# Letting the order search of a causal attention kernel take two heads' transposed scores as one double set of two banks

## The chip, the cores and the metric

The kernel runs on one core of one Trainium2 chip. The metric is the device time of one launch in microseconds (us), given as the median of three runs. A core has a matrix engine (TensorE, PE in the profile), whose weight loads are shown apart as PEld; a vector engine (VectorE, DVE); a scalar engine (ScalarE, ACT); a third compute engine (GpSimd, POOL); and SyncE (SP), which here only issues transfers. Each engine runs its own instructions in the order in which they were written and waits on semaphores for the others. Matrix results land in PSUM, eight banks of 512 fp32 columns by 128 partitions.

## What is computed

One layer on a sequence of 2048 tokens of width 128 with 16 heads of 8: rotary causal attention, a residual and layer norm, then a 128x128 projection with simulated int4 weights plus bias and a low-rank part, a residual and layer norm.

```python
qkv = jnp.einsum('bsd,ed->bse', x, W_qkv)
q = _rope(q, positions)
k = _rope(k, positions)
scores = jnp.einsum('bhqd,bhkd->bhqk', q, k) / jnp.sqrt(jnp.float32(dk))
scores = jnp.where(causal[None, None, :, :], scores, -jnp.inf)
attn = jax.nn.softmax(scores, axis=-1)
out = jnp.einsum('bhqk,bhkd->bhqd', attn, v)
...
x = _layernorm(x + _L0_attn_ref(x, L0_attn_W_qkv, L0_attn_W_o), axis=-1)
x = _layernorm(x + _L0_ffn_ref(x, L0_ffn_kernel, L0_ffn_bias, L0_ffn_a, L0_ffn_b), axis=-1)
```

## The kernel before

**Tiling.** The heads are four groups of four (`g`), the queries four chunks of 512 (`c`), the keys 16 tiles of 128 (`j`). `TASKS` lists 17 tasks, one for each group and chunk, the last pair (group 3, chunk 1) cut into two halves of 256 queries (tasks 15 and 16). The scores are computed twice. An event `("A", n, unit)` of task `n` makes 128 queries by up to 512 keys for two heads (L1231, with mask products L1241 and L1245 on the diagonal) in two neighbouring banks, and VectorE takes the maxima of both banks with one instruction (L1052). When all maxima of a task are there, an event `M` turns them, and they are loaded into rows of `qS`, so that the second product already has the maximum subtracted.

An event `("S", n, j, i)` is the second, transposed product: 128 keys by up to 512 queries (`scores_t`, L1275). `score_sets` says which heads one event takes: while more than 256 queries are left, one head, so a key tile has four sets `i` = 0 to 3 of one matmul each; where 256 or fewer are left, two sets of two heads that share one bank. ScalarE takes the exponential of one set with one instruction (`exponentials`, L974) into `probs`, a ring of `PRING` = 4 key tiles. Where the tile is on the diagonal, GpSimd clears the part above it for all four heads at once (`mask_probs`, L881), after the tile's last set. An event `("PV", n, j)` multiplies the tile's four heads with the values and adds them up in one bank (`values`, L1289). The last `PV` of a task is followed by ScalarE's copy into `oT` (L983), the transposes of `O` (L1298) and two VectorE instructions (L1098, L1100). A finished chunk goes through `POST` 2 to 5, `RSTD`, `NORM` and `BIAS`: PE L1315 to L1321, VectorE statistics L1125 to L1140, and on GpSimd L853, L856 (the power that gives the reciprocal deviation) and L861.

**Halves of the array.** Heads with even number use partitions 0 to 63 of the array, odd ones 64 to 127 (`hl = h % 2`). `A` always fills both halves alike. An `S` of one head fills one half; two neighbouring ones with `i` even and odd run beside each other. `PV`, `M`, `O` and `POST` take the whole array, so half-array work and whole-array work exclude one another and each change between them is a seam.

**What sets the order.** All engines walk the same list `SCHEDULE`, each picking its own part of each event. That list comes from a beam search (`schedule`) when the kernel is built. A `Course` is one partial order with the times at which its engines and eight banks come free; `choices` lists what may come next, `take` books it, and the 200 courses with the least `idle()` are kept at each step. The search also gives out banks: `pair()` finds the two neighbouring banks that come free first, `single()` one bank, and `HELD[event]` keeps what an event got. At run time PE waits before each event for the last users of its banks (`banks_taken`). An `S` counts up `s_done` once, its exponential `exp_done` once, and `SET` gives its number.

## Time and profile before

| | us |
|---|---|
| timed runs | 442.55, 442.62, 444.23 |
| median | 442.62 |
| span of the profiled execution, first to last instruction | 440.4 |
| median less span | 2.2 |
| PE busy in that span | 415.8 (94%) |
| VectorE busy | 379.3 (86%) |
| ScalarE busy | 317.4 (72%) |
| GpSimd busy | 119.3 (27%) |

The profile is of one execution. The 2.2 us between its span and the median is the start and end of the launch together with the spread between executions. PE's busy time is the union of its matmuls, and the end of each is modelled, so a busy PE can still be one of whose halves stands idle.

### The profile page before, as it was taken

To read this page: it belongs to the slowest core of one execution; us is meant where nothing else is said; L and a number is where in the kernel's file an instruction comes from. 1 tells how busy PE (TensorE), PEld (TensorE's weight loads), DVE (VectorE), ACT (ScalarE), POOL (GpSimd) and SP (SyncE) were. 2 spreads that over 40 slices of the span, in tenths; PEclk is the share of its full clock that TensorE was granted. 3 is DMA by queue.
4 is the path that set the end of the run, shared out by engine and by line. 5 is a ranking of instruction groups with operands and counts; after the bars stand their busy time and mean duration, and the time that the engine had idled before them with its cause. 6 is when DMAs were issued, how large, how long until landed. Compare 5 with 4: busy or idle time off the path is not lost.

```text
span 440.4 us, 8586 instructions
## 1 busy us (share of the span) xinstructions
PE 415.8 (94%) x3246; PEld 205.3 (47%) x3246; DVE 379.3 (86%) x491; ACT 317.4 (72%) x643; POOL 119.3 (27%) x188
## 2 busy tenths in 40 slices
PE   5989899799999999999999999999999999999982
PEld 2546445344436353455443644444354454435651
DVE  2878799899999999999999999999987988585585
ACT  2454884386975687777888788878788878898760
POOL 8979602102113100223110322011003012225463
PEclk9999999799999999999999999999999999999996
DMA  7522322210000000022200022200000000000001
GB/s 241 177 97 90 111 81 71 56 30 3 2 0 2 4 1 3 1 80 63 61 3 0 2 66 77 60 3 0 2 1 2 1 3 2 3 25 2 1 26 48
DMA packets 12201, 16.58 MB, mean 38 GB/s; under 512 B 2444, under 2 KB 7324, under 8 KB 12160
## 3 DMA queue, kind: packets, MB, share of 16 engines
q1 hardware_dynamic: 11072, 15.75, 11.3%
q8 instruction: 26, 0.43, 0.4%
q0 software_dynamic: 1088, 0.28, 0.4%
q14 instruction: 15, 0.12, 0.1%
HBM read 10.37 MB, written 5.24 MB: 35 GB/s over the span
## 4 chain that ended last, share of the span: by engine, by line
PE 81%; DVE 8%; ACT 5%; issue 3%; POOL 1%; DMA 1%; POOLq 0%; DVEq 0%; ACTq 0%
PE ps L1289 28%; PE ps L1275 23%; PE ps L1231 17%; DVE pmax L1052 7%; ACT probs L974 4%; PE ps L1199 3%; PE ps L1298 2%; PE ps L1245 1%; PE ps L1241 1%; PE ps L1205 1%; PE ps L1255 1%; PE ps L1317 1%; POOL rstd L856 1%; PE ps L1215 1%; DMA wqkv_sb<-in_L_attn_W_qkv_dram 1%
## 5 line engine op out<-in xcount | busy, mean ns | idle before, releaser
L1052 DVE TENSOR_REDUCE pmax<-ps 128x2 f32<-128x1024 f32 (+3 forms) x273 | 319.2, 1216 | 34.5 <-PE ps L1231 18.7
L974 ACT ACTIVATE probs<-ps 128x512 f32<-128x512 f32 (+2 forms) x576 | 285.4, 583 | 78.1 <-PE ps L1275 76.6
L1275 PE MATMUL ps<-qS,kS 64*128 64x512 f32 (+3 forms) x664 | 163.8, 404 | 2.7 <-DVE pmax L1052 1.3
L1231 PE MATMUL ps<-kS,qS 64*128 64x512 f32 (+3 forms) x640 | 141.9, 414 | 5.5 <-DVE pmax L1052 2.4
L1289 PE MATMUL ps<-probs,vP 128*9 128x512 f32 (+3 forms) x1328 | 144.3, 520 | 0.2
L1275 PEld LDWEIGHTS ps<-qS,kS 64*128 64x128 f32 x664 | 84.5, 186 | 85.5 <-ACT probs L974 61.4
L1231 PEld LDWEIGHTS ps<-kS,qS 64*128 64x128 f32 x640 | 67.1, 185 | 59.8 <-DVE pmax L1052 28.6
L881 POOL TENSOR_SCALAR_AFFINE_SELECT probs<-probs 128x512 f32<-128x512 f32 x64 | 40.3, 635 | 109.7 <-ACT probs L974 109.6
L890 POOL DMA_DIRECT2D qS<-mrows x34 | 19.6, 578 | 167.6 <-DVE mrows L1072 167.4
L1289 PEld LDWEIGHTS ps<-probs,vP 128*9 128x9 f32 x1328 | 22.2, 89 | 42.2 <-issue 24.4
L1245 PEld LDWEIGHTS ps<-causal_x,ident_x 64*128 64x128 f32 x188 | 19.1, 186 | 0.0
L1245 PE MATMUL ps<-causal_x,ident_x 64*128 64x256 f32 (+1 forms) x188 | 18.8, 248 | 0.0
L1241 PEld LDWEIGHTS ps<-causal_x,ident_x 64*128 64x128 f32 x136 | 15.3, 185 | 1.2
L983 ACT COPY oT<-ps 128x512 f32<-128x512 f32 (+1 forms) x17 | 9.6, 566 | 6.2 <-PE ps L1289 6.1
L1241 PE MATMUL ps<-causal_x,ident_x 64*128 64x128 f32 (+1 forms) x136 | 13.0, 230 | 0.0
L1199 PE MATMUL ps<-xT,wT 128*128 128x512 f32 x16 | 9.8, 699 | 1.6 <-DVE xT L1013 0.9
L1298 PE MATMUL ps<-ident,oT 128*128 128x128 f32 x64 | 10.7, 287 | 0.6 <-ACT oT L983 0.6
L897 POOL TENSOR_TENSOR rot<-rot,cs 128x512 f32<-128x512 f32 x8 | 10.1, 1282 | 2.9 <-ACT rot L921 2.9
L856 POOL TENSOR_TENSOR rstd<-rstd,mhalf 128x4 f32<-128x4 f32 (+1 forms) x10 | 9.2, 924 | 0.8
L1298 PEld LDWEIGHTS ps<-ident,oT 128*128 128x128 f32 x64 | 6.7, 141 | 5.3 <-issue 2.8
L1199 PE MATMUL ps<-xT,wTs 128*128 128x512 f32 x16 | 9.1, 651 | 0.0
L1022 DVE TENSOR_TENSOR rot<-ps,cs 128x512 f32<-128x512 f32 x8 | 5.3, 687 | 3.5 <-PE ps L1199 3.4
(116 smaller groups left out, 196.1 us busy)
## 6 DMA issues: line engine op xcount, KB each, us to landing
qS<-q_parts SPq DMA_DIRECT2D x52, 64.0 KB
kS<-k_parts SPq DMA_DIRECT2D x52, 64.0 KB
cs<-rope_tables_dram SPq DMA_DIRECT2D x4, 512.0 KB, 6.5
q_parts<-qp SPq DMA_DIRECT2D x4, 512.0 KB, 2.9
k_parts<-kp SPq DMA_DIRECT2D x4, 512.0 KB, 2.8
x_sb<-in_L_attn_x_dram SPq DMA_DIRECT2D x4, 256.0 KB, 5.7
out_dram<-rot SPq DMA_DIRECT2D x2, 256.0 KB, 2.3
qS<-mrows POOLq DMA_DIRECT2D x30, 8.0 KB, 1.8
```

What stands on the lines that cost most here:

```text
L856: nc.gpsimd.tensor_tensor(rstd[i][:, first:end], rstd[i][:, first:end], mhalf[:, first:end], ALU.pow).then_inc(pool_post[n], 1)
L881: pool.affine_select(out=p, in_=p, compare_op=ALU.is_ge, fill=0.0, base=0, pattern=[[0, HG], [1, TOK]], channel_multiplier=-1).then_inc(ma ...
L890: pool.dma_start(qS[at:at + 2 * SHIFT_STEP + 1:2 * SHIFT_STEP, b, c, :, lo:hi].bitcast(fp32), mrows[0:count, n % 2, a, 0:w].bitcast(fp32)) ...
L974: nc.scalar.activation(probs[:, J % PRING, heads[0]:heads[-1] + 1:2, lo:hi], bank_of(("S", n, j, i))[:, 0:len(heads) * (hi - lo)].rearrang ...
L1052: nc.vector.tensor_reduce(dst, src, AX.X, ALU.max).then_inc(unit_free, 1)
L1199: nc.tensor.matmul(bank, weights, xT[:, c, :], start=True, stop=True).then_inc(bank_done[prep_bank_of((kind, c))[0]], 1)
L1231: last = nc.tensor.matmul(ps[:, HELD[e][hl], at:at + w], qS[rows, b, c, hp, ii * TOK:(ii + 1) * TOK], kS[rows, b, kk, hp, 0:w], start=i == ...
L1241: last = nc.tensor.matmul(ps[:, HELD[e][hl], at + lo:at + TOK], ident_x[rows, x, :], causal_x[rows, x, 0, lo:], start=False, stop=upper == 1)
L1245: last = nc.tensor.matmul(tiles[:, first:first + step // TOK + 1:step // TOK, lo:], ident_x[rows, x, :], causal_x[rows, x, :, lo:], start= ...
L1275: last = nc.tensor.matmul(bank_of(("S", n, j, i))[:, x * w:(x + 1) * w], kS[rows, b, j // TPC, hp, (j % TPC) * TOK:(j % TPC + 1) * TOK], q ...
L1289: last = nc.tensor.matmul(bank_of(("PV", n, 0))[VW * h:VW * h + VC, lo:hi], vP[:, j, HG * g + h, :], probs[:, J % PRING, h, lo:hi], start= ...
L1298: last = nc.tensor.transpose(bank_of(e)[:, t * TOK:(t + 1) * TOK], oT[:, n % 2, t * TOK:(t + 1) * TOK], ident[:, :])
```

## The change

The search gets one more choice. Where `i` is even and the tile has four sets (more than 256 queries left), it may take the sets `i` and `i + 1` together, as an event "SS" in a pair of neighbouring banks. Afterwards such an event is renamed `("S", n, j, i)`, with two banks in `HELD`, and `("S", n, j, i + 1)` does not exist. PE then computes the two heads into two banks with one wait ahead and one count of `s_done` behind; ScalarE takes one exponential of both banks (2 x 512 or 2 x 384 columns) with one wait and one count of `exp_done`. The two matmuls are those of before, one in each half of the array. The last set of a tile is now looked up in `LAST_SET`.

```diff
 def banks_of(e):
-    return 2 if e[0] == "A" else int(e[0] in ("S", "M", "L", "O", "POST") or (e[0] == "PV" and e[2] == 0))
+    return 2 if e[0] in ("A", "SS") else int(e[0] in ("S", "M", "L", "O", "POST") or (e[0] == "PV" and e[2] == 0))
...
+            if i % 2 == 0 and len(score_sets(n, j)) == HG:
+                ready = max(ready, self.pair()[0])
+                if ready < FAR:
+                    out.append((max(self.pe, ready, *self.began), ready, "SS", n, j, i))
...
-        elif kind == "S":
+        elif kind in ("S", "SS"):
             n, j, i = e
-            self.s += 1
-            sets = score_sets(n, j)
-            for h in sets[i]:
+            sets, more = score_sets(n, j), int(kind == "SS")
+            heads = [h for x in sets[i:i + 1 + more] for h in x]
+            for h in heads:
                 end = self.product(h % 2, left(n, j), ready)
-            self.act = max(self.act, end + self.TO_ACT) + 0.09 + len(sets[i]) * left(n, j) / 1200
+            self.act = max(self.act, end + self.TO_ACT) + 0.09 + len(heads) * left(n, j) / 1200
             self.give(self.act + self.TO_PE, self.took)
+            i += more
+            self.s += 1 + more
...
+        event = ("S", *event[1:]) if event[0] == "SS" else event
...
+        def heads_of(n, j, i):
+
+            return sum(score_sets(n, j)[i:i + len(HELD["S", n, j, i])], ())
...
-                heads = score_sets(n, j)[i]
+                heads, banks = heads_of(n, j, i), HELD["S", n, j, i]
+                src = unit_banks(("S", n, j, i))[:, :, 0:hi - lo] if len(banks) == 2 else \
+                    bank_of(("S", n, j, i))[:, 0:len(heads) * (hi - lo)].rearrange("p (h s) -> p h s", h=len(heads))
...
-                nc.scalar.activation(probs[:, J % PRING, heads[0]:heads[-1] + 1:2, lo:hi],
-                                     bank_of(("S", n, j, i))[:, 0:len(heads) * (hi - lo)].rearrange("p (h s) -> p h s", h=len(heads)), ACT.Exp,
+                nc.scalar.activation(probs[:, J % PRING, heads[0]:heads[-1] + 1:3 - len(banks), lo:hi], src, ACT.Exp,
                                      scale=float(DK) ** -0.5).then_inc(exp_done, 1)
...
-                for x, h in enumerate(score_sets(n, j)[i]):
+                banks = HELD["S", n, j, i]
+                for x, h in enumerate(heads_of(n, j, i)):
                     hp, hl = h // 2, h % 2
-                    rows = slice(HALF * hl, HALF * (hl + 1))
-                    last = nc.tensor.matmul(bank_of(("S", n, j, i))[:, x * w:(x + 1) * w], kS[rows, b, j // TPC, hp, (j % TPC) * TOK:(j % TPC + 1) * TOK],
+                    rows, (bank, at) = slice(HALF * hl, HALF * (hl + 1)), (banks[x], 0) if len(banks) == 2 else (banks[0], x * w)
+                    last = nc.tensor.matmul(ps[:, bank, at:at + w], kS[rows, b, j // TPC, hp, (j % TPC) * TOK:(j % TPC + 1) * TOK],
                                             qS[rows, b, c, hp, lo:hi], start=True, stop=True)
```

The order that the search finds has 26 such double sets, so 550 exponentials where there were 576. Six are in task 4, six in task 12, five in task 13, four in task 14, two in task 3, and one each in tasks 2, 6 and 9; all are 512 queries wide. All other work is the same in number and size. But the whole order is another one from about the 65th event on. Counted over the lists of both kernels, the stretches of half-array work (`A` and `S` in a row) were 164 and are 167, and the columns by which one half has more to do than the other within such a stretch, added up, were 43,264 and are 41,472.

The matmuls of PE where the double sets stand closest, in task 13 and at the beginning of task 14. The columns are the line, the operation, what is written and read, the size of the output, and how many in a row; a change of the line between L1275 or L1231 and any of the others is a seam. Before:

```order
L1289 MATMUL ps<-probs,vP 9x512 x4
L1319 MATMUL ps<-ident,rot 128x128 x4
L1275 MATMUL ps<-qS,kS 128x512
L1231 MATMUL ps<-kS,qS 128x512 x2
L1275 MATMUL ps<-qS,kS 128x512 x3
L1321 MATMUL ps<-ffn_q,rot 128x128 x4
L1275 MATMUL ps<-qS,kS 128x512 x4
L1289 MATMUL ps<-probs,vP 9x512 x4
L1231 MATMUL ps<-kS,qS 128x512 x2
L1275 MATMUL ps<-qS,kS 128x512 x2
L1289 MATMUL ps<-probs,vP 9x512 x4
```

The same place in the changed kernel, where L1275 is L1290, L1289 is L1304, L1231 is L1245, L1319 is L1334, L1321 is L1336 and L1255 is L1269:

```order
L1304 MATMUL ps<-probs,vP 9x512 x8
L1334 MATMUL ps<-ident,rot 128x128 x4
L1290 MATMUL ps<-qS,kS 128x512 x2
L1245 MATMUL ps<-kS,qS 128x512 x2
L1255 MATMUL ps<-causal_x,ident_x 128x128 x2
L1255 MATMUL ps<-causal_x,ident_x 128x64 x2
L1290 MATMUL ps<-qS,kS 128x512 x2
L1336 MATMUL ps<-ffn_q,rot 128x128 x4
L1290 MATMUL ps<-qS,kS 128x512 x6
L1304 MATMUL ps<-probs,vP 9x512 x4
L1269 MATMUL ps<-ident,nmax 4x128 x2
L1304 MATMUL ps<-probs,vP 9x512 x4
```

All ten transposed products of this stretch are now five double sets, one of them directly behind the L1334 transposes and three in a row behind L1336; the last maxima of the program (L1245) come earlier than before, and with them `M` of task 16 (L1269).

The last matmuls of PE before the transposes of `O` of task 16 (L1298). Before, behind the output product of chunk 0 (L1321), the four last `PV` stand in a row:

```order
L1319 MATMUL ps<-ident,rot 128x128 x4
L1315 MATMUL ps<-ident,on 128x128 x2
L1275 MATMUL ps<-qS,kS 128x256 x6
L1275 MATMUL ps<-qS,kS 128x128 x4
L1317 MATMUL ps<-wT,cs 128x128 x2
L1321 MATMUL ps<-ffn_q,rot 128x128 x4
L1289 MATMUL ps<-probs,vP 9x256 x12
L1289 MATMUL ps<-probs,vP 9x128 x4
L1298 MATMUL ps<-ident,oT 128x128 x2
```

After, from the same output product (L1336) on:

```order
L1336 MATMUL ps<-ffn_q,rot 128x128 x4
L1304 MATMUL ps<-probs,vP 9x256 x4
L1332 MATMUL ps<-wT,cs 128x128 x2
L1290 MATMUL ps<-qS,kS 128x256 x4
L1290 MATMUL ps<-qS,kS 128x128 x2
L1304 MATMUL ps<-probs,vP 9x256 x8
L1290 MATMUL ps<-qS,kS 128x128 x2
L1304 MATMUL ps<-probs,vP 9x256 x4
L1304 MATMUL ps<-probs,vP 9x128 x4
L1313 MATMUL ps<-ident,oT 128x128 x2
```

Three of the last five score sets now stand behind the output product, and the very last one (the second 128x128 x2) behind two of the four last `PV`.

GpSimd at the same place. Before, both last diagonal masks (L881) stand ahead of the two last-but-one deviations (L853 and L856), the first of them of task 15 (two tiles), the second of chunk 0 (four tiles):

```order
L881 AFFINE_SELECT probs<-probs 128x4x128 x2
L853 TENSOR_SCALAR rstd<-mv 128x2
L856 TENSOR_TENSOR rstd<-rstd,mhalf 128x2
L853 TENSOR_SCALAR rstd<-mv 128x4
L856 TENSOR_TENSOR rstd<-rstd,mhalf 128x4
L861 TENSOR_TENSOR cs<-cs,bias_sb 128x256
```

After, with L894 for L881, L866 for L853, L869 for L856 and L874 for L861:

```order
L894 AFFINE_SELECT probs<-probs 128x4x128
L866 TENSOR_SCALAR rstd<-mv 128x4
L869 TENSOR_TENSOR rstd<-rstd,mhalf 128x4
L894 AFFINE_SELECT probs<-probs 128x4x128
L866 TENSOR_SCALAR rstd<-mv 128x2
L869 TENSOR_TENSOR rstd<-rstd,mhalf 128x2
L874 TENSOR_TENSOR cs<-cs,bias_sb 128x256
```

The deviation of chunk 0 now stands between the two masks, and the last `PV` waits for the second one.

## Rows read from the trace of the kernel before

**Rows 1.** The page: span, and busy time of each engine.

```profile
span 440.4 us, 8586 instructions
PE 415.8 (94%) x3246; PEld 205.3 (47%) x3246; DVE 379.3 (86%) x491; ACT 317.4 (72%) x643; POOL 119.3 (27%) x188
```

**Rows 2.** Windows: stretch, length, busy time and count by engine, clock.

```profile
50.00:100.00 50.00, 46.66 (x341) 22.98 (x337) 46.44 (x46) 33.44 (x69) 8.51 (x13) 0.93 0.24 75
100.00:150.00 50.00, 48.79 (x392) 22.58 (x391) 47.80 (x53) 35.10 (x71) 9.25 (x18) 1.00 0.01 2
150.00:200.00 50.00, 49.52 (x392) 23.25 (x393) 47.55 (x47) 39.43 (x79) 7.07 (x12) 1.00 0.08 22
200.00:250.00 50.00, 49.84 (x400) 23.68 (x400) 46.56 (x54) 39.98 (x80) 8.78 (x15) 1.00 0.09 25
250.00:300.00 50.00, 49.88 (x408) 23.39 (x405) 47.43 (x52) 39.69 (x81) 8.53 (x15) 1.00 0.15 45
300.00:350.00 50.00, 49.93 (x370) 21.94 (x372) 44.98 (x45) 42.97 (x86) 4.54 (x8) 1.00 0.01 1
350.00:400.00 50.00, 49.63 (x441) 23.69 (x437) 38.62 (x65) 41.51 (x86) 11.81 (x19) 1.00 0.03 7
```

**Rows 3.** The page: the chain that ended last, by engine.

```profile
PE 81%; DVE 8%; ACT 5%; issue 3%; POOL 1%; DMA 1%; POOLq 0%; DVEq 0%; ACTq 0%
```

**Rows 4.** Groups with shapes apart: exponentials, busy and mean ns, idle before.

```profile
L974 ACT ACTIVATE probs<-ps 128x512 f32<-128x512 f32 x482 | 252.7, 607 | 65.4 <-PE ps L1275 63.9 <-issue 0.2
...
L974 ACT ACTIVATE probs<-ps 128x256 f32<-128x256 f32 x34 | 12.0, 397 | 5.4 <-PE ps L1275 5.4
```

**Rows 5.** Timeline of ACT from 140 us: start, length, count of a run.

```profile
145.73 3.04 ACT L974 ACTIVATE probs<-ps 128x512 f32<-128x512 f32 x6 [0.17 <-PE ps L1275]
```

**Rows 6.** Timeline of PE, 381 to 394 us.

```profile
381.35 1.90 PE L1289 MATMUL ps<-probs,vP 128*9 128x512 f32 x16
...
391.15 0.49 PE L1231 MATMUL ps<-kS,qS 64*128 64x512 f32 x2
391.49 0.40 PE L1275 MATMUL ps<-qS,kS 64*128 64x512 f32 x2
391.81 1.04 PE L1289 MATMUL ps<-probs,vP 128*9 128x512 f32 x8
392.79 0.73 PE L1275 MATMUL ps<-qS,kS 64*128 64x512 f32 x4
```

**Rows 7.** The chain that ended last, 412 to 441 us: start, length, what.

```profile
414.85 0.98 PE ps L1289 x16
...
418.47 0.44 PE ps L1275 x4
418.91 0.55 PE ps L1289 x8
```

**Rows 8.** Timeline of PE, 418 us to the end.

```profile
423.26 0.68 PE L1317 MATMUL ps<-wT,cs 128*128 128x128 f32 x4
423.78 1.06 PE L1321 MATMUL ps<-ffn_q,rot 128*128 128x128 f32 x8
424.76 1.70 PE L1289 MATMUL ps<-probs,vP 128*9 128x256 f32 x32
```

**Rows 9.** Timelines of DVE and POOL over the same time.

```profile
425.07 0.69 DVE L1125 TENSOR_TENSOR rot<-ps,rot 128x512 f32<-128x512 f32 x1
...
426.58 0.36 DVE L1131 BATCH_NORM_AGGREGATE mv<-stats 128x2 f32<-128x6 f32 x4
...
424.76 1.23 POOL L881 TENSOR_SCALAR_AFFINE_SELECT probs<-probs 128x512 f32<-128x512 f32 x2 [2.25 <-ACT probs L974]
...
427.03 0.23 POOL L853 TENSOR_SCALAR rstd<-mv 128x4 f32<-128x4 f32 x1
427.35 1.04 POOL L856 TENSOR_TENSOR rstd<-rstd,mhalf 128x4 f32<-128x4 f32 x1
```

**Rows 10.** Waits: who waited for whom, us in total, times, longest.

```profile
PEld ps L1275 <- ACT probs L974: 61.4, 103, 1.7
```

More of the change, by code:

```diff
@@ L391, in take @@
             cost = PROLOGUE[self.p][1]
-            self.whole(cost, ready if cost else 0.0)
+            if cost:
+                self.whole(cost, ready)
             self.side = (self.side[0] + cost, self.side[1])
@@ L491 @@
 SET = {e[1:]: i for i, e in enumerate(e for e in SCHEDULE if e[0] == "S")}
+LAST_SET = {e[:2]: e for e in SET}
 PV_AT = {e[1:3]: i for i, e in enumerate(e for e in SCHEDULE if e[0] == "PV")}
@@ L688, in released @@
             eng.wait_ge(*RELEASE[e])
+        def heads_of(n, j, i):
+            return sum(score_sets(n, j)[i:i + len(HELD["S", n, j, i])], ())
         def sets_done(n, j):
-            return SET[(n, j, len(score_sets(n, j)) - 1)] + 1
+            return SET[LAST_SET[(n, j)]] + 1
         def rows_of(n):
@@ L909, in _ @@
                     weight_scale()
-                if e[0] == "S" and (e[1], e[2]) in DIAGONAL and e[3] == len(score_sets(*e[1:3])) - 1:
+                if e[0] == "S" and (e[1], e[2]) in DIAGONAL and e[1:] == LAST_SET[e[1:3]]:
                     mask_probs(e[1], e[2])
```

## The prediction

> **What bounds the kernel now.** I read the page's head first [rows 1]: PE is busy for 415.8 of 440.4 us, VectorE for 379.3 and ScalarE for 317.4. The chain that ended last says the same: 81% of it is PE, 5% ScalarE [rows 3]. An average hides stages, so the table of windows comes next [rows 2]. What to see there is the first number of each line. From 100 to 400 us PE is busy for 48.79 + 49.52 + 49.84 + 49.88 + 49.93 + 49.63 = 297.59 of 300 us, so it stands still for 2.4 us in all; from 50 to 100 us, where TensorE's granted clock was 0.93, for 3.3 us more. ScalarE has 7 to 17 us to spare in each window, VectorE 2 to 11. PE therefore sets the pace nearly everywhere, and its work is of one size in both kernels. Three things can move the end: the 2.4 us of standstill, the way PE's work is packed (seams between half-array and whole-array work, halves that stand empty), and the last 30 us, where queues of work run out and waits are no longer covered.
>
> **The exponentials.** An exponential of 512 columns takes 607 ns, one of 256 columns 397 ns [rows 4]. That is 0.82 ns for a column and 187 ns that do not depend on the width. Six of them in a row take 3.04 us [rows 5], so they follow each other at (3.04 - 0.607) / 5 = 0.487 us: most of the 187 ns already lies under the one before. One of 1024 columns, at 0.82 ns, costs 0.84 us and the 0.067 us that 0.487 leaves over 0.42, so 0.91 us where two cost 0.97. The change saves 26 x 0.07 = 1.8 us of ScalarE; the upper bound is the whole fixed part, 26 x 0.187 = 4.9 us; the lower is below nothing, since nothing here shows a read across two banks by ScalarE, though VectorE's 1024-column maxima are such reads. I take 1.8. None of it is on the path: ScalarE idles for 123 us of the span, and PE, which it would have to speed up, stands still for only 2.4 us. The row that seems to say otherwise, PE's loads of score weights waiting 61.4 us in 103 waits for exponentials [rows 10], is of the loads: the matmuls ahead are still running then, as the windows show.
>
> The Trainium skill, Advanced Engine Details and Errata, section The Read-Write Bubble, says that memory accesses are pipelined within an instruction of ScalarE or VectorE but not between instructions, and advises tiles of 512 or 1024 elements. By it the whole 4.9 us of fixed time would be saved. The trace disagrees: instructions of 607 ns start 487 ns apart [rows 5], so 0.12 us of each already overlaps the next.
>
> **PE's work on a double set.** Two matmuls, one in each half, as before. One wait and one count fewer for each; I cost that at nothing, because it lies under running matmuls, and its bound is the 2.4 us of standstill. A double set wants two neighbouring banks at once, holds both until the joint exponential has read both, and that exponential starts only when both products are there. What may queue behind the wait on PE is everything, since PE works in order. Below, this is the rival on the slow side; in the sum I take 0, because the order puts most doubles where half-array work stands ahead of them.
>
> **Seams.** The order has three stretches of half-array work more (167 for 164). A `PV` alone takes 0.98 us to the next start (391.81 to 392.79), two in a row 1.90 less the 0.06 by which an end overlaps the next start (1.04 - 0.98), so 1.84: a seam costs 1.96 - 1.84 = 0.12 us on that side [rows 6]. On the other side the first pair of half-array products takes 0.34 us to the next start (391.15 to 391.49), while a further pair adds (0.73 - 0.49) = 0.24 [rows 6]: 0.10 us. So 3 x 0.22 = 0.7 us more. Ends: 0, if they fall where PE would wait anyway, and 1.0.
>
> **Empty halves.** A pair of 512-column products costs 0.24 us, so a half that is alone with 512 columns wastes 0.12. The columns out of balance fall from 43,264 to 41,472, by 1792, or 3.5 such products: -0.4 us. Ends: -0.8 (if each costs its full 0.24) and 0.
>
> **The end.** This is the largest term. Before, PE does four `PV` in a row behind chunk 0's output product: 424.76 to 426.46, with no gap, and the masks, done at 424.76 + 1.23 = 425.99, are just in time [rows 8, 9]. After, the second of these masks stands on GpSimd behind the deviation of chunk 0, and that hangs on the same output product. I follow both paths from the end of the output product, which before is 423.78 + 1.06 = 424.84. Path one: VectorE's statistics begin at 425.07 and end at 426.94, GpSimd's two instructions end at 427.35 + 1.04 = 428.39 [rows 9], which is 3.55 us; the mask adds 1.23 / 2 = 0.62; the hand-over to PE some 0.13 (425.99 to the start of the last `PV`, which is its end at 426.46 less some 0.34); that `PV` of 128 queries 0.34. Sum 4.6 us. Path two, PE's own work in that stretch: a `PV` of 256 queries alone 0.55, L1332 0.52 (423.26 to 423.78), six score products 0.53 (0.44 for four, and the narrow pair put at 0.09), two `PV` 0.98, the last score set put at 0.2, and the last two `PV` 0.8 (half of 1.70 is 0.85) [rows 7, 8]. Sum 3.6 us. The path through GpSimd is longer by 1.0 us, and as PE had no gap here before, all of it is new standstill. A second path, last score product, exponential (0.40), mask (0.62) and hand-overs, leads to nearly the same wait, so moving the deviation alone would not remove it. Ends: 0, if VectorE and PE are out of step by that much more than before, and 1.8. What comes after the last `PV` is the same chain, 426.46 to the end, with chunk 0's last norm a little earlier; I take 0, with 0.3 either way.
>
> **Sum.** 0.7 - 0.4 + 1.0 = +1.3 us. The profiled span becomes 440.4 + 1.3 = 441.7, and with the same 2.2 us around it the median 442.6 + 1.3 = **443.9 us**.
>
> **Rivals.**
>
> *The banks of a double come late (slower).* Counted in the order of the changed kernel, nine of the 26 doubles stand directly behind whole-array work, where no half-array product covers a wait, such as the one behind L1334 and the first behind L1336. If the second bank comes one exponential later than the first, PE stands for 0.49 us [rows 5] at each, up to 9 x 0.49 = 4.4 us. Against it: single sets at the same kind of place now stand still for 2.4 us in 300 in all [rows 2]. It would need two of the nine to put the time above 443.9 + 0.9 and so past 0.5%; with five, 2.4 us, the time is 446.3.
>
> *The end is covered (no change).* If PE reaches the last stretch later than VectorE and GpSimd, because other waits grew, the 1.0 us vanishes: 442.6 + 0.3 = 442.9 us.
>
> *ScalarE's relief reaches PE (faster).* If exponentials that end earlier release banks earlier, the 2.4 us of standstill go: 443.9 - 2.4 = 441.5. For it: PE's gaps in [rows 10] name ScalarE. Against it: 1.8 us of relief in 26 places of 576 can't remove waits that are spread over all.
>
> *The bubble rule holds.* If all 4.9 us of fixed time that the widths give [rows 4] reached the end, 443.9 - 4.9 = 439.0 us. This is the section named above; the run in [rows 5] speaks against it, and so does a PE that is never idle.
>
> That the change does nothing is excluded: the order has the 26 doubles.
>
> **How the numbers follow.** The forecast has 0.5 (its own range 443.0 to 444.8), late banks 0.2, the covered end 0.18, relief of 2.4 us 0.07, the full bubble 0.05. A measurement of this kernel tells some 0.5%, 2.2 us, from no change: faster means below 440.4, slower above 444.8. Faster is the bubble and a little of the relief, 0.06. Slower is the late banks and the upper edge of the forecast, 0.25. The rest, 0.69, is no change. The range leaves out the bubble and the worst of the late banks: 441.3 to 446.3, which also holds the ends of the terms (0.7 may be 1.0, 1.0 may be 1.8, and 0.3 behind them).
>
> **What would show it.** Right: ScalarE's 26 wide exponentials at 0.9 to 1.05 us; its busy time down by 2 to 5 us; PE's busy time within 1 us of 415.8 and standstill from 100 to 400 us still 2 to 4 us; a gap on PE of about 1 us in front of the last `PV`, ended by GpSimd's mask, which itself comes directly behind the deviation of chunk 0. Wrong: PE gaps in front of L1290 in tasks 4, 12, 13 and 14, ended by exponentials, of over 2 us in all (late banks); no gap in front of the last `PV`; a span that falls together with PE's gaps (relief). A granted clock below 1.0 between 100 and 400 us, where it is 1.00 in each window now [rows 2], would spoil the comparison altogether.

## The result, and the profile after

| | before | after |
|---|---|---|
| median of the timed runs, us | 442.6 | 447.5 |
| lowest and highest | 442.55, 444.23 | 447.19, 447.87 |
| ratio, with its 95% interval | | 1.0095 [1.0057, 1.0133] |
| span of the profiled execution, us | 440.4 | 446.1 |
| mean granted TensorE clock in it | 0.984 | 0.966 |

The changed kernel is slower by 4.9 us, outside the range on record and beyond its upper end of 446.3. Ratios, intervals and mean spans in this document leave out four single executions that ran over 1.5% above the fastest of their kernel: one of the changed kernel (710.5 us, at full clock) and one each of three variants.

Three things in front of the prediction have to be put right. The diff shown there is an excerpt, and what it leaves out matters. It has a second edit, in the search's books for prologue events that cost PE nothing:

```diff
         else:
             cost = PROLOGUE[self.p][1]
-            self.whole(cost, ready if cost else 0.0)
+            if cost:
+                self.whole(cost, ready)
```

`whole` books whole-array work, and with a cost of 0 it still emptied both halves in the books. It is this edit, not the doubles, that makes the two orders differ from the 65th event on; the first double comes about 35 us later. Two of the 26 doubles, in key tile 1 of task 14, are 384 and not 512 queries wide. And the 2.2 us between span and median is not what a launch adds: the time of every execution whose span is on record is 1.7 to 1.8 us above that span. The profiled execution of the kernel before was one of its fastest.

The head of the page of the changed kernel:

```profile
span 446.1 us, 8556 instructions
...
PE 421.2 (94%) x3246; PEld 204.8 (46%) x3246; DVE 379.3 (85%) x491; ACT 315.9 (71%) x617; POOL 119.5 (27%) x188
```

Against [rows 1], VectorE has the same busy time, GpSimd 0.2 us more, ScalarE 1.5 us less, and PE 5.4 us more, with the same 3246 matmuls. So nearly the whole 5.7 us of span went into matmuls that the profile calls busy. The windows say where part of it is (stretch, length, busy time of PE, PEld, DVE, ACT, POOL, then the granted clock):

```profile
50.00:100.00 50.00, 47.06 (x323) 21.61 (x324) 45.06 (x45) 31.44 (x64) 7.87 (x13) 0.86 0.24 75
100.00:150.00 50.00, 48.19 (x392) 22.58 (x389) 47.90 (x51) 34.65 (x66) 9.11 (x17) 1.00 0.01 2
150.00:200.00 50.00, 49.87 (x386) 22.95 (x386) 45.94 (x47) 40.47 (x80) 7.31 (x12) 0.97 0.07 20
200.00:250.00 50.00, 49.95 (x401) 23.22 (x398) 46.73 (x54) 38.98 (x78) 8.48 (x14) 1.00 0.10 28
250.00:300.00 50.00, 49.86 (x409) 23.60 (x407) 46.93 (x51) 39.32 (x79) 8.54 (x14) 1.00 0.15 45
300.00:350.00 50.00, 49.62 (x375) 20.96 (x373) 47.26 (x47) 40.39 (x78) 4.97 (x8) 1.00 0.01 1
350.00:400.00 50.00, 49.91 (x431) 24.54 (x429) 40.47 (x65) 42.06 (x78) 9.42 (x15) 1.00 0.01 2
```

From 100 to 400 us PE stands still for 300 - 297.40 = 2.6 us, before for 2.4 [rows 2]. The gaps did not grow. The clock did change: 0.86 for 0.93 from 50 to 100 us, and 0.97 for 1.00 from 150 to 200. Asked for the low stretch alone, the changed kernel and the kernel before give:

```profile
74.60:88.30 13.70, 13.07 (x63) 5.74 (x65) 12.17 (x15) 6.46 (x12) 2.85 (x5) 0.50 0.20 56
```

```profile
81.80:88.60 6.80, 6.48 (x25) 3.04 (x25) 4.71 (x5) 4.53 (x9) 0.00 (x0) 0.50 0.29 80
```

Half of 2.4 GHz is 1.2 GHz, and it lasted 13.7 us for 6.8. In both kernels the stretch lies around the place where the `S` of task 1 run out and those of task 2 are not ready: the first of these start at 81.7 us before and at 82.9 us in the changed kernel. Shortly before the clock fell, PE had stood still for VectorE's maxima. In the changed kernel (timeline of PE: start, length, count; the bracket is the idle time ahead and what ended it):

```profile
73.03 0.50 PE L1245 MATMUL ps<-kS,qS 64*128 64x512 f32 x2 [0.52 <-DVE pmax L1066]
73.38 0.34 PE L1290 MATMUL ps<-qS,kS 64*128 64x384 f32 x1
74.07 0.50 PE L1290 MATMUL ps<-qS,kS 64*128 64x256 f32 x2 [0.36 <-DVE pmax L1066]
```

In the kernel before:

```profile
78.83 0.50 PE L1231 MATMUL ps<-kS,qS 64*128 64x512 f32 x2 [1.12 <-DVE pmax L1052]
79.96 1.07 PE L1231 MATMUL ps<-kS,qS 64*128 64x512 f32 x4 [0.63 <-DVE pmax L1052]
```

The wide exponentials are as expected, 1.025 us (groups of the changed kernel, shapes apart):

```profile
L989 ACT ACTIVATE probs<-ps 128x512 f32<-128x512 f32 x434 | 228.4, 608 | 55.8 <-PE ps L1290 54.3
...
L989 ACT ACTIVATE probs<-ps 128x1024 f32<-128x1024 f32 x24 | 23.8, 1025 | 9.0 <-PE ps L1290 9.0
```

And the end has the gaps that were forecast, only larger (timeline of PE of the changed kernel):

```profile
427.01 1.05 PE L1304 MATMUL ps<-probs,vP 128*9 128x256 f32 x16
427.99 0.43 PE L1290 MATMUL ps<-qS,kS 64*128 64x128 f32 x2
428.95 0.62 PE L1304 MATMUL ps<-probs,vP 128*9 128x256 f32 x8 [0.52 <-POOL probs L894]
430.89 0.41 PE L1304 MATMUL ps<-probs,vP 128*9 128x128 f32 x8 [1.32 <-POOL probs L894]
```

The same stretch on GpSimd: mask, deviation of chunk 0, mask.

```profile
428.26 0.64 POOL L894 TENSOR_SCALAR_AFFINE_SELECT probs<-probs 128x512 f32<-128x512 f32 x1 [5.60 <-ACT probs L989]
428.87 0.23 POOL L866 TENSOR_SCALAR rstd<-mv 128x4 f32<-128x4 f32 x1
429.18 1.04 POOL L869 TENSOR_TENSOR rstd<-rstd,mhalf 128x4 f32<-128x4 f32 x1
430.20 0.64 POOL L894 TENSOR_SCALAR_AFFINE_SELECT probs<-probs 128x512 f32<-128x512 f32 x1
```

So there were four suspects: the double sets, the second edit, the clock, and the end. One of the signs for late banks could be read at once. From 50 to 425 us the changed kernel's PE has a single wait in front of L1290 that an exponential ended, of 0.3 us (the view of waits); over 2 us had been named as the sign. The waits there that VectorE's maxima ended come to 1.6 us in the changed kernel and to 1.3 before.

### The profile page after: what moved, and what is told of

Same layout as the page of the kernel before. It is cut to its first block, busy times and chain, and to the rows that moved or that the text cites. A ratio compares the mean times of both kernels' runs of the same rounds, so it can differ in the third digit from the quotient of the medians.

```text
span 446.1 us, 8556 instructions
## 1 busy us (share of the span) xinstructions
PE 421.2 (94%) x3246; PEld 204.8 (46%) x3246; DVE 379.3 (85%) x491; ACT 315.9 (71%) x617; POOL 119.5 (27%) x188
## 4 chain that ended last, share of the span: by engine, by line
PE 81%; ACT 6%; DVE 5%; issue 4%; POOL 2%; DMA 1%; POOLq 0%; SPq 0%; DVEq 0%; ACTq 0%
PE ps L1304 28%; PE ps L1290 23%; PE ps L1245 17%; ACT probs L989 5%; DVE pmax L1066 4%; PE ps L1213 3%; PE ps L1313 2%; PE ps L1259 1%; PE ps L1219 1%; PE ps L1255 1%; PE ps L1332 1%; DMA qS<-mrows 1%; PE ps L1336 1%; PE ps L1269 1%; PE ps L1229 1%
## 5 line engine op out<-in xcount | busy, mean ns | idle before, releaser
L989 ACT ACTIVATE probs<-ps 128x512 f32<-128x512 f32 (+3 forms) x550 | 284.7, 602 | 82.8 <-PE ps L1290 80.8
L1290 PE MATMUL ps<-qS,kS 64*128 64x512 f32 (+3 forms) x664 | 165.6, 406 | 2.4 <-DVE pmax L1066 1.6
L1245 PE MATMUL ps<-kS,qS 64*128 64x512 f32 (+3 forms) x640 | 147.3, 418 | 4.4 <-issue 2.1
L1304 PE MATMUL ps<-probs,vP 128*9 128x512 f32 (+3 forms) x1328 | 146.5, 525 | 3.0 <-POOL probs L894 2.0
L1290 PEld LDWEIGHTS ps<-qS,kS 64*128 64x128 f32 x664 | 84.5, 188 | 89.5 <-ACT probs L989 64.4
L1245 PEld LDWEIGHTS ps<-kS,qS 64*128 64x128 f32 x640 | 70.0, 188 | 53.4 <-DVE pmax L1066 26.2
L894 POOL TENSOR_SCALAR_AFFINE_SELECT probs<-probs 128x512 f32<-128x512 f32 x64 | 40.4, 638 | 120.0 <-ACT probs L989 119.7
L1304 PEld LDWEIGHTS ps<-probs,vP 128*9 128x9 f32 x1328 | 21.8, 89 | 47.5 <-issue 25.6
L1259 PE MATMUL ps<-causal_x,ident_x 64*128 64x128 f32 (+1 forms) x188 | 18.9, 248 | 0.0
L1255 PEld LDWEIGHTS ps<-causal_x,ident_x 64*128 64x128 f32 x136 | 15.0, 185 | 1.4
L1255 PE MATMUL ps<-causal_x,ident_x 64*128 64x128 f32 (+1 forms) x136 | 12.8, 230 | 0.0
L1154 DVE TENSOR_SCALAR rot<-rot,mv,rstd 128x128 f32<-128x128 f32 x16 | 5.7, 419 | 7.2 <-POOL rstd L869 7.2
L869 POOL TENSOR_TENSOR rstd<-rstd,mhalf 128x4 f32<-128x4 f32 (+1 forms) x10 | 9.2, 924 | 0.8
```

Source lines behind the costliest of these rows:

```text
L894: pool.affine_select(out=p, in_=p, compare_op=ALU.is_ge, fill=0.0, base=0, pattern=[[0, HG], [1, TOK]], channel_multiplier=-1).then_inc(ma ...
L989: nc.scalar.activation(probs[:, J % PRING, heads[0]:heads[-1] + 1:3 - len(banks), lo:hi], src, ACT.Exp, scale=float(DK) ** -0.5).then_inc( ...
L1245: last = nc.tensor.matmul(ps[:, HELD[e][hl], at:at + w], qS[rows, b, c, hp, ii * TOK:(ii + 1) * TOK], kS[rows, b, kk, hp, 0:w], start=i == ...
L1255: last = nc.tensor.matmul(ps[:, HELD[e][hl], at + lo:at + TOK], ident_x[rows, x, :], causal_x[rows, x, 0, lo:], start=False, stop=upper == 1)
L1259: last = nc.tensor.matmul(tiles[:, first:first + step // TOK + 1:step // TOK, lo:], ident_x[rows, x, :], causal_x[rows, x, :, lo:], start= ...
L1290: last = nc.tensor.matmul(ps[:, bank, at:at + w], kS[rows, b, j // TPC, hp, (j % TPC) * TOK:(j % TPC + 1) * TOK], qS[rows, b, c, hp, lo:hi ...
```

## The experiments

They ran on three chips, four kernels on each, always beside runs of the kernel before on the same chip. That kernel's median there was 443.0 to 443.9 us, its mean span 442.0 to 442.3 us, since its single executions spread from 442.0 to 448.1. So kernels are compared by their ratio to it. The medians are over all executions of a kernel.

| kernel | median, us | ratio [95%] | span, clock of its profile |
|---|---|---|---|
| the changed kernel again | 448.5 | 1.0091 [1.0047, 1.0136] | 446.8, 0.969 |
| double sets, old books | 445.1 | 1.0034 [1.0001, 1.0066] | 441.2, 0.979 |
| new books, no double sets | 448.5 | 1.0109 [1.0038, 1.0180] | 445.1, 0.985 |
| changed, doubles taken apart | 448.9 | 1.0101 [1.0069, 1.0134] | 444.9, 0.976 |
| changed, doubles from 160 us only | 442.7 | 0.9972 [0.9933, 1.0011] | 440.4, 0.982 |
| changed, PE kept busy in two stages | 446.8 | 1.0055 [1.0017, 1.0092] | 446.3, 0.973 |
| changed, end moved in part | 447.3 | 1.0067 [1.0039, 1.0095] | 446.2, 0.962 |
| changed, end moved in full | 446.6 | 1.0068 [1.0032, 1.0105] | 444.5, 0.974 |
| doubles, old books, end moved | 441.7 | 0.9955 [0.9923, 0.9986] | 439.4, 0.985 |
| the same again, 5 rounds | 442.6 | 0.9962 [0.9932, 0.9992] | 442.1, 0.978 |
| the same, doubles taken apart | 441.8 | 0.9967 [0.9934, 1.0001] | 442.7, 0.977 |
| the same, PE kept busy at the end | 442.3 | 0.9963 [0.9932, 0.9993] | 440.7, 0.985 |

### The two edits apart

Double sets with the old books. The edit to the changed kernel:

```diff
-            if cost:
-                self.whole(cost, ready)
+            self.whole(cost, ready if cost else 0.0)
```

> Only the choice of double sets; the search books cost-free prologue events as in the kernel before (with that, the order of the first 358 events, to some 140 us, is that of before). 34 doubles. Its last stretch is that of the changed kernel. If the second, small edit of the diff (cost-free prologue events no longer empty the array's halves in the search's books) caused the early order with the long stretch at 1.2 GHz, this shows TensorE at half clock only around 82 to 89 us (6.8 us, as before), not 74.6 to 88.3, and still the 1.8 us of gaps before the last PV: 444.5 to 446 us. If the doubles themselves cost the time: 447 us or more.

Measured: 445.1 us, ratio 1.0034. In its profile the low stretch lasts 6.8 us from 81.0 us, as before, and the gaps of 0.52 and 1.32 us before the last `PV` are there, at the same lengths as in the changed kernel. It has more doubles than the changed kernel, 34 for 26, and costs a third of what that one costs. So having double sets is not by itself what costs 4 us.

The new books without doubles, which is the kernel before with only the second edit:

```diff
-            self.whole(cost, ready if cost else 0.0)
+            if cost:
+                self.whole(cost, ready)
```

> Only the small second edit (cost-free prologue events leave the halves alone in the search's books); no doubles. The order of the first 181 events, to some 72 us, is that of the changed kernel. If the early order brings the long slow-clock stretch: 13.7 us at 1.2 GHz from about 75 us, and a time 1 to 3 us above before, 444 to 446 us. If doubles are the cause: 442.6 within 1 us.

Measured: 448.5 us, ratio 1.0109, from four executions only, hence the wide interval. With no double set in it, it is as slow as the changed kernel. But the reason that I expected was wrong: its low stretch lasts 6.8 us, not 13.7, and the mean clock of its profile is 0.985, the highest among the slow kernels. Over its four executions it was at the lower level (worked out below) for 20.4 us in the mean, no longer than the kernel before (21.4). This order loses its time at full clock.

The order until 160 us as with the new books, doubles only after that:

```diff
+def JOINED(course, n, j, i):
+    return i % 2 == 0 and len(score_sets(n, j)) == HG and (course.pe >= 160)
...
-            if i % 2 == 0 and len(score_sets(n, j)) == HG:
+            if JOINED(self, n, j, i):
```

> The changed kernel with its books, but double sets are offered only from 160 us of the search's time on; the order until then is that of p2_reckoning_only, 41 doubles. If the early order under the new books is what costs: ratio 1.005 or more in spite of more doubles. If doubles in tasks 2 to 4 cost (waits at 81 and 144 us): 0.998 or less.

Measured: 442.7 us, ratio 0.9972. It walks the same list as the kernel without doubles for the first 443 events, to some 175 us in the search's time, and has 41 doubles. So neither the new books' early order nor doubles cost the time by themselves: one early order ends 1.1% above before and, with another continuation, 0.3% below (an interval that includes no difference). This refutes the first branch of my expectation. It does not prove the second, that the doubles of tasks 2 to 4 cost, since the kernel with old books has five in task 4 by 155 us of the search's time, four of them in its first two key tiles, and doesn't lose as much.

### The double sets in place

Each double becomes two single sets, one behind the other, in the two banks that the double had; nothing else moves:

```diff
-        event = ("S", *event[1:]) if event[0] == "SS" else event
+        if event[0] == "SS":
+            n, j, i = event[1:]
+            for x in (1, 0):
+                placed.append((begin, dve, ("S", n, j, i + x)))
+                HELD["S", n, j, i + x] = (took[x],)
+            continue
```

> The changed kernel's order with each of the 26 double sets taken apart again: two single sets one after the other, each in one of the two banks that the double had, 576 exponentials. If the double sets cost the time (waits for two banks at once, the joint exponential starting later): 1 to 3 us faster than the changed kernel, and no slow-clock stretch at 150 us. If the order costs it: the same within 0.5 us. If one wide exponential is worth something: up to 1 us slower.

Measured: ratio 1.0101, against 1.0091 for the changed kernel beside it. The doubles show no cost; the 0.4 us between the medians is in their favour, and the intervals, some 1.5 to 2 us to each side, don't separate it from nothing. The same cut was made in the better kernel of the next section.

> c1_p1_tail with its 34 double sets taken apart into singles in the same banks, same order otherwise. If the gain of c1_p1_tail comes from the wide exponentials, it is lost: ratio 1.000 or more. If it comes from the order that the search found with the extra choice and from the end: 0.995 to 0.997.

Measured: 0.9967 for 0.9962 and 0.9955. Here two profiles can be laid side by side, because the clock took the same course in both, low from 50 us and from 84 us for 6.8 us each, and again from 436 us: spans of 442.7 us taken apart and 442.1 us with 34 doubles. By this one pair a wide exponential in place is worth 0.6 / 34 = 0.02 us, less than the 0.07 that the prediction took for ScalarE alone. That speaks against the late banks as well: if doubles had waited for their second bank, taking them apart would have helped. The ratios alone would leave room for a cost of 1 us or so; the pair and the one wait of 0.3 us leave little.

### The end

First the last score set ahead of the four last `PV`, and on GpSimd the deviation of chunk 0 behind both masks:

```diff
     placed.reverse()
+    for moved, ahead in ((("S", 16, 7, 1), ("PV", 16, 4)), (("RSTD", 14, 1), ("RSTD", 15, 0))):
+        at = [x[2] for x in placed].index(moved)
+        item = placed.pop(at)
+        at = [x[2] for x in placed].index(ahead)
+        placed.insert(at, item)
```

> The changed kernel with two events moved in the end: the very last score set ahead of the last four PV (where it stood before), and the deviation of chunk 0 behind both masks on GpSimd. The gaps of 0.52 and 1.32 us in front of the last two PV should go: 447.5 - 1.8 + some 0.1 = 445.8 us. Rival: the exponentials and masks of the last tiles come too late anyway, 447.2 us.

Measured: 447.3 us, ratio 1.0067. The gaps before the last `PV` shrink from 1.84 us to one of 0.88, but a new wait of 0.9 us comes up behind VectorE (its timeline in this run). The norm of chunk 0 (L1159) now waits for the later deviation, and the reciprocal for task 16 (L1117), ready since PE's transposes ended at 431.36, queues behind it until 432.29:

```profile
431.26 1.11 DVE L1159 TENSOR_SCALAR rot<-rot,mv,rstd 128x128 f32<-128x128 f32 x4 [2.60 <-POOL rstd L874]
432.29 0.20 DVE L1117 RECIPROCAL rsum<-ps 128x8 f32<-128x8 f32 x1
```

A move that takes a wait from GpSimd's queue has to be followed by its consumer in VectorE's queue. The full set also puts chunk 0's norm behind `O` of task 16, and `NORM` and `BIAS` of task 15 ahead of it, as before:

```diff
+    for moved, ahead in ((("S", 16, 7, 1), ("PV", 16, 4)), (("RSTD", 14, 1), ("PV", 16, 6)), (("NORM", 15, 0), ("O", 16)), (("BIAS", 15), ("O", 16)), (("NORM", 14, 1), ("POST", 16, 2))):
...
```

> The changed kernel with the same full set of moves in the end as c1_p1_tail, its early order and books unchanged. If the end is worth 1.3% less 0.95% as in the pair p1_doubles_only and c1_p1_tail (0.8%), the ratio to before falls from 1.009 to 1.001 to 1.003, with what remains being the early order. If the end matters only together with the other order: 1.007 or more.

Measured: 446.6 us, ratio 1.0068, no better than the partial move, against 1.0091 (the intervals overlap). In the order with old books and 34 doubles, the same full set:

> Double sets with the search's books as before (p1_doubles_only), and the end put as it stood before: last score set ahead of the last four PV, the deviation of chunk 0 behind both masks and behind that of task 15, and its norm on VectorE behind O of task 16, not ahead of it as in e5_tail. The end theory: 1 to 1.8 us less than p1_doubles_only had, so 441 to 442 us where before has 442.6. Rival: the wait moves on to another engine as in e5_tail, the same as p1_doubles_only.

Measured: 441.7 us, ratio 0.9955, with an interval that ends below 1, against 1.0034 without the moves. Its timeline of PE:

```profile
422.09 0.68 PE L1294 MATMUL ps<-qS,kS 64*128 64x256 f32 x8
422.70 1.05 PE L1308 MATMUL ps<-probs,vP 128*9 128x256 f32 x16
424.63 1.00 PE L1308 MATMUL ps<-probs,vP 128*9 128x256 f32 x16 [0.88 <-POOL probs L898]
426.21 0.41 PE L1317 MATMUL ps<-ident,oT 128*128 128x128 f32 x2 [0.58 <-ACT oT L1001]
```

One gap of 0.88 us is left: two `PV` stand ahead of the masked ones, and the path score, exponential, mask is longer than they are. It was run again with five rounds.

> c1_p1_tail once more, with more rounds: 0.9955 within 0.003 if the gain is real.

Measured: 0.9962 [0.9932, 0.9992]. Twice the interval ends below 1, so the gain over the kernel before stands, if small: about 1.8 us.

The gap in front of the last `PV` is not all that the end costs. The profiles of the double sets with old books, without and with the moves, from 425 to 440 us:

```profile
425.00:440.00 15.00, 5.53 (x28) 3.72 (x28) 7.88 (x29) 1.49 (x4) 6.33 (x12) 0.64 0.12 33
```

```profile
425.00:440.00 15.00, 4.23 (x36) 2.67 (x28) 7.92 (x29) 1.39 (x4) 6.56 (x13) 0.77 0.13 36
```

Without the moves the clock falls at 429.1 us, with them at 433.2, and from the end of the last `PV` to the end of the program it takes 14.65 and 13.78 us. In the means over the executions, which ran on two chips, the moves take 3.0 us off the span (443.4 to 440.4), and the time at the lower level falls from 25.5 to 16.0 us, 5.8 us of which the two profiles show in this last stretch. So the moves gain by the clock as well as by the gap. The kernel before and the changed one differ in the same way. The clock falls at 433.4 and 433.0 us, but that is 6.9 us behind the end of the last `PV` before and 1.7 us behind it in the changed kernel, so more of what follows runs at the lower level. The same four products, before and in the changed kernel:

```profile
429.63 0.61 PE L1321 MATMUL ps<-ffn_q,cs 128*128 128x128 f32 x4
```

```profile
435.08 1.06 PE L1336 MATMUL ps<-ffn_q,cs 128*128 128x128 f32 x4
```

From the end of the last `PV` to the end it is 13.96 us before and 14.84 in the changed kernel. With the full set of moves in the changed kernel the clock still falls 1.9 us behind the last `PV`, and the rest takes 14.77 us, which fits its small gain.

### The clock

Extra products for PE in the two stages where it stood still. The first pair of products of an `A` and the products of an `S` are repeated into the same banks before the semaphore is counted, 26 pairs in all. Each repeat is overwritten, so the results stay as they are:

```diff
+                for _ in range(WARM.get(e, 0)):
+                    for hl in range(2):
+                        rows = slice(HALF * hl, HALF * (hl + 1))
+                        nc.tensor.matmul(ps[:, HELD[e][hl], 0:w], qS[rows, b, c, hp, ii * TOK:(ii + 1) * TOK],
+                                         kS[rows, b, kk, hp, 0:w], start=True, stop=True)
...
+                for x, h in [*enumerate(heads_of(n, j, i))] * (1 + WARM.get(("S", n, j, i), 0)):
```

> The changed kernel with the first pair of products of ten A units between 69 and 83 us repeated once or twice, and of four A units and the first two key tiles of task 4 (144 to 150 us) repeated once: more work for PE where it stands still, same results. Clock theory: the two low stretches (13.7 us at 75, 3.4 us at 150) shrink or go, and with 10 us more at 2.4 GHz the time falls by 1.5 to 3 us, to 444.5 to 446, although PE does some 5 us more of products. Rival (waits for banks and for the maxima set that stage, the clock is a symptom): the same or up to 2 us slower than 447.5.

Measured: 446.8 us, ratio 1.0055 for 1.0091, although PE has 26 more pairs to do, which at 0.24 us a pair [rows 6] is 6 us of products. In its profile the stage at 70 to 90 us runs at full clock:

```profile
50.00:60.00 10.00, 9.39 (x43) 4.17 (x41) 6.62 (x7) 5.44 (x13) 4.09 (x7) 0.52 0.41 136
...
70.00:80.00 10.00, 9.67 (x91) 5.64 (x93) 9.56 (x10) 2.52 (x6) 1.27 (x2) 1.00 0.24 70
80.00:90.00 10.00, 9.71 (x81) 5.34 (x78) 9.25 (x12) 5.83 (x11) 2.41 (x4) 1.00 0.20 61
```

Over its ten executions the time at 1.2 GHz is 15.9 us in the mean, for 29.4 in the changed kernel (worked out below). This one execution had a low stretch of 10.2 us from 50.4 us instead, ahead of any product that was added, where the first profile of the changed kernel had none and the second one of 3.4 us. Which waits turn into a low stretch differs from one execution to the next.

> The changed kernel once more, to stand beside the other variants on one chip. If the time depends on how long TensorE is granted only half its clock, the single executions of it and of before should lie on a line of span against mean clock, the changed kernel above before by some 1 to 2 us at equal clock; if the clock is no cause, span and clock are unrelated within a kernel.

Measured: 448.5 us, ratio 1.0091. The single executions show how much the clock is worth. From span and mean clock one gets the time at the lower level, 2 x (1 - clock) x span. For the kernel before it goes from 14.1 us (span 440.3, clock 0.984) to 34.8 us (446.1, 0.961), and a line through its 35 executions on one of the chips rises by 0.28 us of span for each us at the lower level, with a correlation of 0.96. With every execution of every kernel taken against its own kernel's mean, the slope is 0.27. The changed kernel was at the lower level for 29.4 us in the mean of 11 executions, that before for 21.4 in the mean of 89 on the three chips. So 8.0 x 0.27 = 2.1 us of the 4.5 us between their mean spans (446.65 and 442.16) go with the clock. This is a correlation within one program, so what differs is only the execution. The run with extra products is the trial of it: 13.5 us less at the lower level are worth 3.6 us by this slope, and its mean span is 1.6 us shorter, so the added products would have cost 2.0 of their 6 us. The saving is seen; this split of it is an estimate.

The clock at the end, tried with 13 matmuls into an unused bank during PE's last waits:

```diff
+            def keep_running(k):
+                released(pe, last_on)
+                for _ in range(k):
+                    nc.tensor.matmul(ps[:, spare, :], kS[:, 1, 0, 0, 0:TOK], qS[:, 1, 0, 0, :], start=True, stop=True)
...
```

> As c1_p1_tail, and 13 matmuls of 512 columns into a bank that nothing uses any more, in PE's waits behind the last PV (two ahead of O, two ahead of POST 2, one, seven and one ahead of the following three of task 16). Clock theory for the end: the low stretch that now begins around 429 to 433 us does not begin before the end, the last products take half as long, 0.5 to 1 us less than c1_p1_tail. Rival: PE is not late there, and the added products stand in the way: 0 to 0.5 us more.

Measured: 442.3 us, ratio 0.9963, against 0.9955 and 0.9962 without it. No gain. The mean time at the lower level falls to 12.6 us from 16.5, but the mean span stays at 440.5 us (440.4 and 440.6 without). The added matmuls may stand in the way of the others; no run shows it.

### What is left: halves that stand empty

The slow order without doubles, with as little time at the lower level as the kernel before, points to a loss that is neither a gap nor the clock. PE's busy time is the union of its matmuls, so a stretch in which one half works and the other waits counts as busy. I worked this out from the traces: each matmul of an `A` or an `S` was given to its half by its place in the order, and the time in which just one half had a matmul, with no whole-array one running, was added up from 160 to 400 us, where the clock was full. The ends of matmuls are modelled, so these figures are good for comparing kernels, to some 0.5 us:

| kernel | one half alone, us | PE idle, us |
|---|---|---|
| before | 22.5 | 1.2 |
| changed (two profiles) | 25.1 and 25.5 | 0.8 and 0.7 |
| changed, doubles taken apart | 25.5 | 0.9 |
| new books, no doubles | 27.1 | 0.7 |
| double sets, old books | 20.7 | 0.8 |
| the same, end moved | 20.3 | 0.8 |
| changed, doubles from 160 us only | 21.0 | 1.3 |

The slow orders (ratios 1.009 to 1.011) are those with more of it, with and without doubles; the other three (0.996 to 1.003) have less of it than the kernel before. Time with one half alone is worth half of itself: (25.3 - 22.5) / 2 = 1.4 us for the changed kernel. That it is the cause was not tried by an experiment of its own; it is a reading of the traces whose order fits all of the eight. Its size does not fit the kernel that led here. The new books without doubles have a mean span of 446.9 us, 4.7 above before, at no lower clock, and (27.1 - 22.5) / 2 = 2.3 us is half of that. The rest stays open.

## Why the prediction was wrong

The step that failed is "its work is of one size in both kernels", taken to mean that PE's time for it is of one size too, but for +0.7 of seams and -0.4 of empty halves. PE's busy time was forecast within 1 us of 415.8 and came out at 421.2. In the terms of the sum, the granted clock had been put at nothing and measured 2.1 of the 4.5 us between the mean spans. The empty halves had been put at -0.4 and measured +1.4. The end had been put at 1.0 and its gaps measured 1.84.

**What bounds the kernel** was right: PE, and hardly any gap from 100 to 400 us (2.6 us for 2.4). What I drew from it was wrong. Besides the packing and the last 30 us, only 2.4 us were to move: but 5.4 us went into the busy time itself, through the clock and through half-empty stretches, and a busy share of 99% shows neither.

**The exponentials** were right in duration (1.025 us for the 1.03 that 187 ns and 0.82 ns a column give) and in that nothing of it is on the path. Busy time fell by 1.5 us, near the 1.8 taken and far from 4.9, though short of the 2 to 5 named as a sign. The bubble rule of the Trainium skill, Advanced Engine Details and Errata, section The Read-Write Bubble, did not show as a gain: 34 wide exponentials brought some 0.6 us. The section gives no figure for what an instruction pays; that all of the 187 ns would be saved was my reading of it, and it is this reading that the runs speak against.

**The double set on PE**, costed at nothing, was right as far as these runs resolve, and the late-banks rival wrong. The time ended near that rival's 446.3, but taking the doubles apart gains nothing, and PE's standstill was unchanged. Its chance should not be read as borne out.

**Seams** at +0.7 were not measured by themselves. **Empty halves** at -0.4 had the wrong sign: +1.4 in its place. Both were counted in the order and priced as if each stretch ran with nothing to wait for. By the order the changed kernel has less out of balance (41,472 columns for 43,264); in the traces it had 2.8 us more with one half alone. Of what was measured from 160 to 400 us, the columns out of balance in the order make only 13.5 us of 22.5 before and 13.1 of 25.3 after, at 2400 columns a us. The rest comes from when products start, and what held them back was not traced.

**The end** was right in place and mechanism, and mis-sized: 0.52 + 1.32 = 1.84 us of gaps for 1.0, on the upper end of the 1.8 given. My path started at chunk 0's output product; in fact the first mask already came late (GpSimd had waited 5.60 us for the exponentials), and the deviation then stood between it and the second. What follows the last `PV` had been taken as unchanged, with 0.3 either way, and took 0.9 us more (14.84 for 13.96), at the lower clock. No run moved the deviation alone; with the last score set moved too, 0.88 us of wait were left, which fits the remark on the second path, and a cost that I had not named came up: the norm of chunk 0 then blocks VectorE. Undoing the end was worth 0.2% in the changed kernel, inside its noise, and 0.8% in the one with old books.

**The clock** was in the prediction only as something that "would spoil the comparison" between 100 and 400 us. But [rows 2] had 0.93 from 50 to 100 us in plain sight, which is 6.8 us at the lower level in the one place where PE starves. An order that changes that place can lengthen or shorten it. And the sign itself came: 0.97 from 150 to 200 us, a low stretch of 3.4 us from 149.7. In the two profiles the lower level lasts 16.3 us longer in the changed kernel: 6.8 at 75 us, 3.4 at 150 and 6.1 at the end. In the means over executions it is 8.0 us longer, which made 2.1 of the 4.5 us.

**The second edit** was in the diff and I left it out, of the text and of the sum. It decides which order the search finds. It has no fixed price: with the same early order came ratios of 1.0109 and 0.9972.

The sum, for the mean spans of 11 executions of the changed kernel and 89 of the kernel before: 4.5 us = 2.1 (clock) + 0.7 (the end at equal clock: the full set of moves takes 1.2 us off the mean span, 0.6 of which goes with the clock) + 1.4 (halves, from the profiles) + 0.3 that stays open. What is shown by experiment is that the order makes the loss and not the doubles in it, and that filling waits of PE and rearranging the end each change the time; this division is an estimate.

## What to carry to other kernels

Where a search sets the order, one more choice or one changed entry in its books gives a different order everywhere, and that moved this kernel by -0.4% to +1.1%, while taking the new kind of instruction out of an order that stayed moved it by 0.1%, inside the noise. To learn what an edit is worth, keep the order and change the edit alone, or the other way round. Where an engine works in halves, its busy share hides a half that waits; look also at any window whose granted clock is below 1, and at every queue in the last stretch, where a moved step must be followed to its consumer on the next engine, and where a gap can also bring the clock's fall forward.

## What was not expected of the hardware

The same program on the same chip ran from 440.3 to 446.3 us of span, in step with its mean granted clock, 0.984 to 0.961; the other two chips gave nearly the same. In the profiles kept, the low stretches fell at the same few places in the order, shortly behind waits of PE, most of them for maxima (around 50, 75 to 91 and 150 us), but not at all of them in each execution, and for 3.4 to 13.7 us; one more came in every profile in the last 15 us. Single executions of this kernel can be compared at equal clock: 0.27 us for each us at 1.2 GHz in place of 2.4.
